# Seven products in another sequence, with three weight places in the gate stage

**Trace summary.** The page is one execution under the profiler, slowest core; times in us unless marked ns, Lnnn a source line. Parts: engine busy times, 40 slices in busy tenths (PEclk is TensorE's granted clock), DMA queues, the critical chain, the costliest instruction groups (busy, mean ns, idle before and its releaser), DMA issues.

```text
span 2669.5 us, 30009 instructions; the slowest of 8 cores (2655.9 to 2669.5 us)
## 1 busy us (share of the span) xinstructions
PE 2331.9 (87%) x10300; PEld 1013.2 (38%) x10300; DVE 1152.1 (43%) x1554; ACT 490.9 (18%) x718; POOL 173.5 (7%) x332
## 2 busy tenths in 40 slices
PE   3777788999998999998977887899999989999988
PEld 1333333444443444443432333344444434444433
DVE  2756662323235332326457666533232343233264
ACT  2333331111111111111033333311111111111100
POOL 0000000000000000000000000000000000000000
PEclk9788889999999999999987888999999999999999
DMA  5433334545444544556744333245454545444463
GB/s 118 105 64 56 56 56 69 83 78 87 79 79 75 83 79 79 82 82 137 166 110 95 64 63 53 51 79 84 82 85 78 84 72 87 79 79 79 80 154 90
DMA packets 57744, 224.39 MB, mean 84 GB/s; under 512 B 7424, under 2 KB 7424, under 8 KB 53504
## 3 DMA queue, kind: packets, MB, share of 16 engines
q0 software_dynamic: 47232, 188.76, 42.5%
q1 hardware_dynamic: 9216, 33.56, 3.6%
q10 hardware_dynamic: 1152, 0.14, 0.0%
HBM read 394.40 MB, written 16.78 MB: 154 GB/s over the span
## 4 chain that ended last, share of the span: by engine, by line
PE 72%; DVE 12%; DMA 10%; issue 5%; ACT 1%; DVEq 0%; ACTq 0%; POOLq 0%; SPq 0%
PE psum L614 63%; DMA act<-w12r 9%; PE psum L556 5%; DVE sums L687 3%; DVE act L723 2%; PE psum L478 2%; DMA bias_sb<-biasc 1%; PE psum L454 1%; DVE psum L813 1%; DVE act L665 1%; DVE act L662 1%; DVE act L649 1%; DVE act L705 0%; DVE act L702 0%; DVE act L782 0%
## 5 line engine op out<-in xcount | busy, mean ns | idle before, releaser
L614 PE MATMUL psum<-act,raw 128*128 128x512 bf16 x4608 | 1024.0, 380 | 21.3 <-DVE part L893 15.1
L614 PE MATMUL psum<-act,sums 128*128 128x512 bf16 x3456 | 782.6, 379 | 121.2 <-DVE sums L687 121.2
L614 PEld LDWEIGHTS psum<-act,raw 128*128 128x128 bf16 x4608 | 452.1, 98 | 570.7 <-issue 33.6
L556 PE MATMUL psum<-act 128*128 128x512 bf16 x1792 | 462.0, 420 | 123.1 <-DVE psum L813 100.2
L614 PEld LDWEIGHTS psum<-act,sums 128*128 128x128 bf16 x3456 | 333.7, 98 | 546.6 <-issue 156.9
L1047 ACT ACTIVATE act<-psum,sh_sb 128x512 bf16<-128x512 f32 x256 | 175.9, 687 | 1329.7 <-DVE psum L895 895.9
L687 DVE TENSOR_TENSOR sums<-sums,raw 128x2048 bf16<-128x2048 bf16 x72 | 88.2, 1225 | 657.6 <-PE psum L614 657.6
L556 PEld LDWEIGHTS psum<-act 128*128 128x128 bf16 x1792 | 183.0, 106 | 402.2 <-issue 249.0
L891 DVE TENSOR_TENSOR part<-part,psum 128x512 f32<-128x512 f32 x72 | 49.5, 688 | 277.9 <-PE psum L614 277.9
L1001 ACT ACTIVATE part<-psum 128x512 f32<-128x512 f32 x192 | 114.1, 597 | 137.6 <-PE psum L556 129.4
L913 DVE TENSOR_TENSOR psum<-psum,part 128x512 f32<-128x512 f32 x72 | 50.3, 699 | 189.6 <-PE psum L614 189.6
(11 more groups left out here) (61 smaller groups left out, 706.7 us busy)
## 6 DMA issues: line engine op xcount, KB each, us to landing
raw<-h1r POOLq DMA_DIRECT2D x128, 512.0 KB, 5.2
raw<-h2r POOLq DMA_DIRECT2D x128, 512.0 KB, 5.4
act<-w12r POOLq DMA_DIRECT2D x32, 1024.0 KB, 8.5
raw<-w3r POOLq DMA_DIRECT2D x32, 512.0 KB, 6.2
act<-xT SPq DMA_DIRECT2D x16, 512.0 KB, 8.9
x1d<-act SPq DMA_DIRECT2D x16, 512.0 KB, 2.6
act<-x1d SPq DMA_DIRECT2D x16, 512.0 KB, 8.8
outT<-act SPq DMA_DIRECT2D x16, 512.0 KB, 3.9
```

The lines of the kernel that those rows point to most:

```text
L556: m = e.matmul(bank(GB[p]), g_lhs(j, p, k), xin(x, k), start=(k == 0 and n in "125"), stop=(k == 3), skip_group_check=n in "6743")
L614: m = e.matmul(pbank(layer, j, p), lhs[:, k * P:(k + 1) * P], row(IN[layer][x], k), start=(k == 0 and p in ("P1", "P5", "P6", "P7")), stop ...
```

**Timings so far.**

| what | value |
|---|---|
| time, median of 3 runs | 2678.59 us (2666.7 to 3021.39) |
| the profiled execution | 2671.15 us, span of its slowest core 2669.5 us |
| TensorE (PE) matmuls busy | 2331.9 us, 87% of the span, 10300 of them |
| VectorE (DVE) busy | 1152.1 us, 43% |
| ScalarE (ACT) busy | 490.9 us, 18% |
| chain that ended last, by engine | PE 72%, DVE 12%, DMA 10%, issue 5%, ACT 1% |
| a 1 MB gate weight load, issue to landing (median) | 8.5 us, 32 of them |
| a 0.5 MB weight load of h1 or h2 | 5.2 and 5.4 us |
| VectorE, an add of 128x512 in the gate stage (L803) | 697 ns |
| VectorE, a gating product of 128x512 (L830) | 749 ns |
| VectorE, a block sum of 128x1024 between layers (L723) | 682 ns |
| VectorE, a weight sum of 128x2048 (L687) | 1225 ns |

**Computes.**

```python
x = x + cumsum(layernorm(x) @ W.T + bias, over blocks of 1024 features)
h = layernorm(x)
h = silu((h @ w1.T) * s1) * ((h @ w2.T) * s2)   # 1024 -> 4096
h = gelu((h @ h1.T) * sh1)                      # 4096 -> 4096
h = gelu((h @ h2.T) * sh2)                      # 4096 -> 4096
x = x + (h @ w3.T) * s3                         # 4096 -> 1024
```

**Modification.** The order of the seven products in a pair becomes P5, P7, P1, P6, P2, P4, P3 (P1 before P5 in the first pair of a layer). In the gate stage the order is 2, 6, 5, 7, then product 1 of the next step, then 4 and 3; the PSUM banks rotate from step to step; the weights have three places in place of two, and their sums have two places elsewhere. VectorE adds up output 22 before the hidden sums of the step before. Seven of eight T3 and T1 sums of the next layer are formed in the last pair of a layer. The constants are loaded in two transfers in place of eight, TensorE's start waits for one of them, and the queue of the weights starts after the fourth tile of x. Buffers are placed anew to fit (not shown).

```diff
-ORDER_FIRST = ("P1", "P2", "P7", "P5", "P6", "P4", "P3")
-ORDER = ("P1", "P7", "P5", "P6", "P2", "P4", "P3")
-GATE_ORDER = ("A1", "G1", "A2", "G2", "A6", "G6", "A5", "G5", "A7", "G7", "A4", "G4", "A3", "G3")
+ORDER_FIRST = ("P1", "P5", "P7", "P6", "P2", "P4", "P3")
+ORDER = ("P5", "P7", "P1", "P6", "P2", "P4", "P3")
 NJ = 16
+
+
+def gate_order(j):
+
+    names = [(j, "A1"), (j, "G1")] if j == 0 else []
+    names += [(j, f + n) for n in "2657" for f in "AG"]
+    if j + 1 < NJ:
+        names += [(j + 1, "A1"), (j + 1, "G1")]
+    return names + [(j, f + n) for n in "43" for f in "AG"]
...
+def early_between():
+
+    return [(x, g) for x in ("T3", "T1") for g in range(TG - 1)]
+
+
+def late_between():
+
+    return ([("T3", TG - 1), ("T1", TG - 1)] + [("T2", g) for g in range(6)],
+            [("T2", g) for g in range(6, TG)] + [("T4", g) for g in range(TG)])
 
...
-                    yield (layer, c, g, n)
+            first, second = late_between()
+            for n, g in early_between() + first + second:
+                yield (layer, c, g, n)
 
 
...
-        x_f = act[:, 0:2 * QE].bitcast(F32)
...
+        x_f = [act[:, q * QE:(q + 1) * QE].bitcast(F32) for q in (0, 6)]
...
-        GB = {"A1": 0, "A6": 0, "A7": 0, "A4": 0, "A2": 1, "A5": 2, "A3": 2,
-              "G1": 4, "G6": 4, "G7": 4, "G4": 4, "G2": 5, "G5": 6, "G3": 6}
-
-        PB = {"P1": 3, "P2": 3, "P5": 0, "P3": 0, "P6": 1, "P7": 2, "P4": 2}
+        GB = {"1": 0, "6": 0, "7": 0, "4": 0, "2": 2, "5": 4, "3": 4}
+
+        def gbank(j, p):
+            return bank((6 * j + GB[p[1]] + (p[0] == "G")) % 8)
+
+
+        PB = {"P1": 0, "P2": 0, "P5": 1, "P3": 1, "P6": 3, "P7": 2, "P4": 2}
         BASE = {"h1": 0, "h2": 16, "w3": 32}
...
         def g_raw(j):
-            return quad(9 + j % 2)[:, 0:2 * SLOT]
+            q = j % 3
+            return quad(4 + q // 2)[:, q % 2 * 2 * SLOT:(q % 2 + 1) * 2 * SLOT]
 
         def g_sum(j):
-            return quad(9 + j % 2)[:, 2 * SLOT:4 * SLOT]
+            return sums[:, 0:2 * SLOT] if j % 2 == 0 else quad(5)[:, 2 * SLOT:4 * SLOT]
+
+        def g_landed(e, c, j):
+
+            e.wait_ge(s_w12[j % 3], 16 * ((6, 5, 5)[j % 3] * c + j // 3 + 1))
 
         def g_block(ap, m):
...
             def load_gate(c, j):
-                if j >= 2:
-                    e.wait_ge(s_pe, G[("w12", c, j - 2, "G3")])
-                    e.wait_ge(v_s12, 4 * (NJ * c + j - 1))
-                elif j == 1:
-                    e.wait_ge(s_pe, G[("SS2", c, 0)])
+                if j >= 3:
+                    e.wait_ge(s_pe, G[("w12", c, j - 3, "G4")])
+                    e.wait_ge(v_s12, 4 * (NJ * c + j - 2))
                 elif c > 0:
                     e.wait_ge(s_pe, G[("w3", c - 1, 3, "P4")])
-                e.dma_start(out=g_raw(j), in_=w12r[j]).then_inc(s_w12[j % 2], 16)
-
+                e.dma_start(out=g_raw(j), in_=w12r[j]).then_inc(s_w12[j % 3], 16)
+
+            e.wait_ge(s_x[3], 16)
             for c in range(NCH):
                 load_pair("w", c, 0)
-                load_gate(c, 0)
-                load_gate(c, 1)
+                if c == 0:
+                    e.wait_ge(s_w[PLAN[("w", 0, 0, "d")][0]], 16)
+                for j in range(3):
+                    load_gate(c, j)
                 load_pair("h1", c, 0)
-                for j in range(2, NJ):
+                for j in range(3, NJ):
                     load_gate(c, j)
...
-            def gate(c, j):
-                for p in GATE_ORDER:
-                    n = p[1]
-                    if p == "A1":
-                        e.wait_ge(s_w12[j % 2], 16 * (8 * c + j // 2 + 1))
-
-                    if n == "1":
-                        if j > 0:
-                            if p == "A1":
-                                e.wait_ge(a_act, NACT[("w12", c, j - 1, "21")])
-                            else:
-                                e.wait_ge(v_gate, NGATE[(c, j - 1, "21")])
-                        else:
+            def gate(c, order):
+                for j, p in order:
+                    f, n = p
+
+                    if n in "125":
+                        back, what = {"1": (j - 2, "12"), "2": (j - 1, "21"), "5": (j - 1, "22")}[n]
+                        if back >= 0 and f == "A":
+                            e.wait_ge(a_act, NACT[("w12", c, back, what)])
+                        elif back >= 0:
+                            e.wait_ge(v_gate, NGATE[(c, back, what)])
+                        elif n == "1":
                             e.wait_ge(v_xadd, ND * (c + 1))
                             e.wait_ge(v_var, 3 * c + 3)
-                    elif n == "2" and j > 0:
-                        if p == "A2":
-                            e.wait_ge(a_act, NACT[("w12", c, j - 1, "11")])
-                        else:
-                            e.wait_ge(v_gate, NGATE[(c, j - 1, "11")])
-                    elif n == "5" and j > 0:
-                        if p == "A5":
-                            e.wait_ge(a_act, NACT[("w12", c, j - 1, "12")])
-                        else:
-                            e.wait_ge(v_gate, NGATE[(c, j - 1, "12")])
-                    elif n == "6":
-                        e.wait_ge(a_copy, NCOPY[("w12", c, j, p[0] + "1")])
-                    elif n == "7":
-                        e.wait_ge(a_copy, NCOPY[("w12", c, j, p[0] + "6")])
-                    elif n == "4":
-                        e.wait_ge(a_copy, NCOPY[("w12", c, j, p[0] + "7")])
                     elif n == "3":
-                        e.wait_ge(v_add, NADD[("w12", c, j, p[0] + "22")])
-
+                        e.wait_ge(v_add, NADD[("w12", c, j, f + "22")])
+                    else:
+                        e.wait_ge(a_copy, NCOPY[("w12", c, j, f + {"6": "1", "7": "6", "4": "7"}[n])])
+
+                    if p == "A1":
+                        g_landed(e, c, j)
                     if n in "5673":
                         e.wait_ge(v_s12, 4 * (NJ * c + j) + {"5": 1, "7": 2, "6": 3, "3": 4}[n])
                     x = RHS["P" + n]
                     if j == 0 and x[0] == "T":
                         e.wait_ge(v_t, NT[("w12", c, 0, x)])
                     for k in range(4):
-                        if j == 0 and n in "123" and p[0] == "A":
+                        if j == 0 and n in "123" and f == "A":
                             i, h = {"1": (k, 0), "2": (4 + k, 0), "3": (4 + k, 1)}[n]
                             e.wait_ge(v_xn, 2 * ND * c + 2 * i + h + 1)
-                        m = e.matmul(bank(GB[p]), g_lhs(j, p, k), xin(x, k),
+                        m = e.matmul(gbank(j, p), g_lhs(j, p, k), xin(x, k),
                                      start=(k == 0 and n in "125"), stop=(k == 3),
                                      skip_group_check=n in "6743")
                     m.then_inc(s_pe)
...
-                            if p == "P5":
-                                e.wait_ge(v_gate if j else a_act,
-                                          NGATE[(c, NJ - 1, "21")] if j else NACT[("w12", c, NJ - 1, "21")])
-                            elif p == "P6":
-                                e.wait_ge(v_gate if j else a_act,
-                                          NGATE[(c, NJ - 1, "11")] if j else NACT[("w12", c, NJ - 1, "11")])
-                            elif p == "P7":
-                                e.wait_ge(v_gate if j else a_act,
-                                          NGATE[(c, NJ - 1, "12")] if j else NACT[("w12", c, NJ - 1, "12")])
+                            if j == 0:
+                                at, what, f = {"P1": (NJ - 2, "12", "A"), "P5": (NJ - 2, "12", "G"),
+                                               "P7": (NJ - 1, "21", "A"), "P6": (NJ - 1, "21", "G")}[p]
                             else:
-                                e.wait_ge(v_var, 3 * c + 3)
+                                at, what, f = {"P1": (NJ - 1, "22", "A"), "P5": (NJ - 1, "22", "G"),
+                                               "P7": (NJ - 1, "12", "A"), "P6": (NJ - 1, "12", "G")}[p]
+                            if f == "A":
+                                e.wait_ge(a_act, NACT[("w12", c, at, what)])
+                            else:
+                                e.wait_ge(v_gate, NGATE[(c, at, what)])
...
-            e.wait_ge(s_cst, 16 * 8)
+            e.wait_ge(s_one, 16)
             for c in range(NCH):
                 front(c)
                 for j in range(NJ):
-                    gate(c, j)
+                    gate(c, gate_order(j))
                 for layer in LAYERS:
...
+                if g == 0 and what != "T1":
+
+                    e.wait_ge(s_pe, G[(before_, c, NJ - 1, {"T3": "P5", "T2": "P7", "T4": "P1"}[what])])
                 if what == "T3":
                     e.wait_ge(a_act, NACT[(before_, c, k + 1, "12")])
-                    if g == 0:
-                        e.wait_ge(s_pe, G[(before_, c, NJ - 1, "P3")])
                 elif what == "T2":
...
```

(150 more changed lines are left out.)

8 lines of the change are left out of this document (2 added, 6 removed).

**After the run.** The kernel now needs 12.2% less time.

The kernel after takes 2347.28 us (median of 4 runs, 2346.49 to 2349.28) against 2674.99 us before: a ratio of 0.8785, 95% interval 0.876 to 0.8811. The median before is of four times, of which 3021.39 us belongs to a disturbed execution; such executions are left out of the ratio and of all comparisons here, and without it the median is 2671.39 us. The spans of the profiled executions are 2344.9 and 2669.5 us, both of core 2.

What follows compares the result with a forecast made beforehand. TensorE was taken to bound the kernel, with the change acting where it stands idle. Gains of 121 + 20 + 135 + 15 = 291 us off 2671 gave 2380 us, range 2345 to 2445.

Steps and rivals of the forecast that it cites:

- 121 us for the sequence: Layer pairs: with P5 first, P7 and P1 cover the weight sum P6 waits for, gaining nearly all of 121 us.
- 20 for the boundaries: Four layer boundaries: forming most block sums of the next layer during the last pair gives back about 20 us.
- the listed waits: Pairs: TensorE waits some 1.7 us before each P6 for one weight sum, 121 us in all.
- 135 us, 13 us a step: Gate stage: steps fall from 17.3 to 13 us, gaining about 135 us in two chunks.
- 11 to 12.5 us a step with its hand-offs: Gate stage: the time VectorE was said to need for each step, from which 13 us was expected.
- three remedies: Gate stage: third place starts loads earlier, add moves before hidden sums, next step's P1 fills the gap; together about 135 us.
- The strongest counter-argument: TensorE without pauses gets a lower clock: at 0.8 pair matmuls cost some 440 us more, about 2820 us; given little chance.
- The start: Kernel start: 43 us of waiting for the last constant becomes a wait for x itself, gaining 15 us.
- the front stays: Front and last store: these other terms were said to stay as before, with no gain or loss.

**Why the prediction was right, and where its terms were off.**

The kernel went from 2675 to 2347 us. The forecast was 2380 us with a range of 2345 to 2445, so direction, mechanism and range were right; the gain was forecast as 291 us and is 325 us by the profile. That the time lies in the range, 2 us above its lower end, is partly luck. The three parts with a forecast gained 54 us more than was said (pairs 13, gate stage 28, start 12), and 20 us were lost in the second front and at the end, which were said to stay. With the loss in the second front removed the kernel took 2327.85 us, below the range.

The main cause is that TensorE no longer stands idle inside the pairs and the gate steps, which took 2451.3 us of the span before and 2133.8 us after. Putting the old sequence back in the pairs alone cost 126.9 us; putting the old order, the two places and the old release of the loads back in the gate stage cost 149 us. Both stages now run at one matmul in 215.8 ns almost without a gap: 417.95 of 420 us busy in the pairs, 190.91 of 192 in the gate stage.

**The pairs (forecast 121 us for the sequence, 20 for the boundaries).** Right, and shown by undoing. With the old sequence of products alone the kernel took 2474.2 us, 126.9 us more, with 66 waits for the weight sum of 1.67 us each; the sum is formed in place, over the weight sum that P5 reads, so it can begin only after P5, and with P7 and P1 in between it is ready. With the block sums formed late alone it took 2364.9 us, 17.6 us more. The stages of the pairs became 154.4 us shorter together. The forecast was some 13 us short, mostly because it took the listed waits as the whole cost. Before, a pair followed the other after 26.0 us, where its matmuls take 24.17 us back to back. A pause thus costs 1.83 us while 1.67 are listed, as the last matmul before it runs out its full 0.38 us.

**The gate stage (forecast 135 us, 13 us a step).** Right in kind, too small. It gained 163.2 us, and a step takes 12.0 us, which is TensorE's own time (56 x 0.2158 = 12.1 us). Before, a step was a closed loop, here one turn of it from the chain of waits of the kernel before:

```profile
1577.16 8.49 DMA act<-w12r
...
1590.15 0.70 DVE psum L813
1591.09 3.32 PE psum L556 x8
...
1595.00 8.11 DMA act<-w12r
```

The load held up VectorE's sums, behind them stood the add (L813) for which product 3 of that step (the 8 matmuls) waited, and product 3 released the next load: 17.8 us in this turn. The term that was mis-sized is VectorE's, "11 to 12.5 us a step with its hand-offs", from which I took 13; a step of VectorE's measures 12.1. VectorE keeps TensorE's pace, as its timeline in the kernel after shows:

```profile
197.69 0.68 DVE L669 TENSOR_TENSOR act<-act 128x1024 bf16<-128x1024 bf16 x1
...
200.29 1.29 DVE L821 TENSOR_TENSOR psum<-psum,part 128x512 f32<-128x512 f32 x2
...
202.66 0.41 DVE L709 TENSOR_TENSOR act<-act 128x512 bf16<-128x512 bf16 x1
...
209.78 0.68 DVE L669 TENSOR_TENSOR sums<-act 128x1024 bf16<-128x1024 bf16 x1
```

From the first weight sum (L669) of a step to that of the next are 12.09 us, with no idle time before either, and the add that P3 waits for (L821) stands ahead of the hidden sums (L709).

The forecast named three remedies, without a price for each: a third place, the add ahead, P1 of the next step in the gap. The change has a fourth that it did not name: product 4 releases a load, and no longer product 3. With the third place idle core 2 lost 40.7 us in its gate stages and 32.5 us in all; with the old order of products and adds the kernel lost 8 us. With both undone, and the release by product 3 again, the gate stages of core 2 lost 149.5 us and a step took 16.7 us. So these remedies together make most of the gain. How it divides among them stays open: the release by product 3 put the pause and product 3 in front of the next load again, 7.5 us in the step looked at, and by the estimate from that trace the same run with a release by product 4 would lose only some 30 us. That run was not made.

**The clock.** The strongest counter-argument was that TensorE, kept busy, would be granted a lower clock. The opposite happened: the gate stage was at 0.88 before and is at 0.99, and the pairs stayed at 1.00. With order, place and release put back the gate stage was at 0.90 again, and behind a pause of 3.9 us the weight loads of the matmuls followed each other every 0.43 us, which is the lower of the two levels (1.2 GHz), where 0.2158 us is the upper (2.4 GHz). In the chain of the kernel before, the 8 matmuls that released the next load took 3.15 us on average over 25 steps (1.90 to 3.59 us); at the upper level they take 8 x 0.2158 + 0.165 = 1.9 us. So about 1.2 us of the 5 us that a step was too long came from the clock, and they went away with the pause. The Trainium skill says the same of the cause (TensorE: Matmul & The Clock Gate, section "What's actually happening"): the throttled state is the default, and activity releases it. This trace agrees, with 0.88 and 0.99; two cores of another run, told of in the last section, were busy nearly all the time at 0.81, which it does not account for.

**The start (forecast 15 us).** It gained 27.0 us. I counted part of the 43.2 us that TensorE stood for the last constant. But the 16 matmuls of the first statistics stood behind it as well, one every 0.43 us, 6.3 us in all. Now they run while x arrives, and the mean is taken at 22.8 us in place of 49.6 us. This is read from the two chains of waits; no run undid it.

**What the forecast left out.** It said that the front stays. The second front grew from 89.7 to 107.2 us. All three gate loads of the second chunk now start as soon as the last pair lets go of the buffers (before, the second of them was issued at 1422.4 us, 75 us after the first), and they run beside the last output and the x tiles on which the front waits. Those took 16.3 and 10.5 us to land in place of 5.9 and 4.1. With the loads held until x had landed the kernel took 2327.85 us, 19.4 us less than the change as it stands, and the front 88.4 us. That is a gain given back later. The Trainium skill has the rule (DMA: Bandwidth & Descriptors, section "Issuing engines are not separate DMA queues"): transfers of all issuing engines run on the same 16 DMA engines and interleave. This trace agrees, with SyncE's store at 16.3 us beside GpSimd's loads and at 3.8 us without them.

**What stays open.** Besides the division among the remedies: of the 163.2 us that the gate stage gained, 13.7 us were still there with order, place and release put back. They may be due to the rotating banks and the second place of the sums, which were not tried apart. The 2.4 us at the end were not traced.

**What to carry to other kernels.**

When a product needs an operand that another engine can form only after an earlier product, put independent products of about that engine's time between the two: here two products of 3.45 us hid a sum of 1.23 us and its hand-off, some 121 us over 66 pairs. When a load and the product that waits for it form a loop, look at what releases the load: here product 3, which did not read the weights' place, released it, and so each pause delayed the next load. When several remedies aim at one stall, undo them singly and together, and see that the joint run undoes nothing else: here the single runs lost 32 and 8 us and the joint one 149, but it moved the release as well. And when a deeper buffer lets a load start earlier, look at what it then runs beside: three loads that nobody needed yet cost 19 us here until they were held back.

**What was not expected of the hardware.**

Behind a pause of 3.9 us in a gate step TensorE went on at the lower level of its clock (a weight load every 0.43 us), and the chain of the next load passed through those slow matmuls; with pauses of 1.7 us in the pairs the clock stayed at 1.00. In the kernel before a stall thus cost about a third more than its wait (1.2 us beside 100.2 / 28 = 3.6 us).

With the third place idle, the slowest core (6) had a granted clock of 0.75 from 100 to 140 us and 0.81 from 140 to 180 us, while core 2, with the same program, had 0.97 and 1.00, and core 6 was busy for 37.99 of those first 40 us and 39.64 of the next. Core 7 beside it had 0.76 and 0.81. Core 6's steps were longer at first, and it ended 11.6 us after core 2. Why these two cores stayed below 1.00 is not shown by this run.
